# Attention in 128x32 TensorE tiles: three score banks with 512-wide exponentials, two double banks with 1024-wide maxima, one set of key tiles, loops written out

**Trace summary.** The page is one execution under the profiler, slowest core; times in us unless marked ns, Lnnn a source line. Parts: engine busy times, 40 slices in busy tenths (PEclk is TensorE's granted clock), DMA queues, the critical chain, the costliest instruction groups (busy, mean ns, idle before and its releaser), DMA issues.

```text
span 1874.5 us, 52622 instructions
## 1 busy us (share of the span) xinstructions
PE 1755.1 (94%) x21489; PEld 753.9 (40%) x21489; DVE 1413.3 (75%) x2890; ACT 1136.2 (61%) x1341; POOL 42.9 (2%) x61
## 2 busy tenths in 40 slices
PE   3488899999999999999999999999999988999998
PEld 2357413444444444444344444444444243333343
DVE  5886898999999999999899999999999044022020
ACT  2323106777777777777677777777777954454533
POOL 0300300000000000000000000000000000000000
PEclk9799658999999999999999999999999998999999
DMA  6303610000212000021100021100000041000000
GB/s 194 112 1 74 171 30 10 11 2 11 60 38 46 2 11 2 23 59 44 31 2 11 4 51 38 43 22 6 7 2 2 2 130 73 1 11 11 0 12 12
DMA packets 58718, 64.26 MB, mean 34 GB/s; under 512 B 9722, under 2 KB 54524, under 8 KB 57980
## 3 DMA queue, kind: packets, MB, share of 16 engines
q1 hardware_dynamic: 55948, 57.78, 12.1%
q0 software_dynamic: 768, 2.10, 0.3%
q10 hardware_dynamic: 1776, 1.14, 0.3%
HBM read 48.15 MB, written 12.65 MB: 32 GB/s over the span
## 4 chain that ended last, share of the span: by engine, by line
PE 70%; DVE 21%; issue 4%; ACT 3%; DMA 1%; DVEq 0%; SPq 0%; ACTq 0%
PE pv_ps L1184 16%; PE mx_ps L1149 16%; PE sc_ps L1172 16%; DVE mp L912 15%; PE sc_ps L1032 11%; PE mx_ps L1032 5%; PE pv_ps L1032 3%; ACT PX L606 2%; DMA CK<-in_ctx 1%; DVE bn L760 1%; DVE xnew L773 1%; PE mx_ps L1191 1%; DVE tmp L764 0%; DVE X L768 0%; ACT sq_junk L508 0%
## 5 line engine op out<-in xcount | busy, mean ns | idle before, releaser
L912 DVE TENSOR_REDUCE mp<-mx_ps 128x1 f32<-128x512 f32 (+1 forms) x2048 | 1169.0, 627 | 61.0 <-PE mx_ps L1149 52.1
L606 ACT ACTIVATE PX<-sc_ps 128x1024 f32<-128x1024 f32 (+1 forms) x928 | 897.5, 1020 | 301.1 <-PE sc_ps L1172 301.0
L1149 PE MATMUL mx_ps<-KM,QS 96*32 96x512 bf16 (+1 forms) x8192 | 699.1, 374 | 20.0 <-DVE mp L912 12.8
L1172 PE MATMUL sc_ps<-QS,KX 99*32 99x512 bf16 x7360 | 560.6, 381 | 8.3 <-ACT PX L606 4.7
L1184 PE MATMUL pv_ps<-PX,Vg 128*32 128x512 f32 (+1 forms) x3712 | 483.9, 595 | 0.4 <-ACT PX L606 0.4
L1149 PEld LDWEIGHTS mx_ps<-KM,QS 96*32 96x32 bf16 x8192 | 223.3, 96 | 475.8 <-DVE mp L912 281.8
L1172 PEld LDWEIGHTS sc_ps<-QS,KX 99*32 99x32 bf16 x7360 | 193.1, 97 | 247.9 <-issue 76.5
L634 ACT ACTIVATE GE<-sc_ps 128x1024 f32<-128x1024 f32 x128 | 124.0, 1021 | 89.9 <-PE sc_ps L1032 89.9
L1184 PEld LDWEIGHTS pv_ps<-PX,Vg 128*32 128x32 f32 (+1 forms) x3712 | 110.0, 110 | 65.0 <-issue 1.6
L1032 PE MATMUL sc_ps<-UT,w1b 64*128 64x512 f32 x512 | 127.4, 616 | 3.6 <-ACT GE L634 3.6
L1015 DVE TENSOR_TENSOR Z<-pv_ps,CB 128x512 f32<-128x512 f32 x8 | 5.5, 692 | 122.0 <-PE pv_ps L1032 122.0
(11 more groups left out here) (153 smaller groups left out, 846.9 us busy)
## 6 DMA issues: line engine op xcount, KB each, us to landing
QS<-q_parts SPq DMA_DIRECT2D x96, 64.0 KB, 2.2
KM<-k_parts SPq DMA_DIRECT2D x28, 192.0 KB, 3.6
KX<-k_parts SPq DMA_DIRECT2D x28, 192.0 KB, 3.3
KM<-k_parts SPq DMA_DIRECT2D x28, 128.0 KB, 3.5
KX<-k_parts SPq DMA_DIRECT2D x28, 128.0 KB, 3.3
k_parts<-PB SPq DMA_DIRECT2D x12, 256.0 KB, 3.0
q_parts<-PB SPq DMA_DIRECT2D x12, 256.0 KB, 3.2
k_parts<-CP SPq DMA_DIRECT2D x3, 832.0 KB, 6.0
```

Of the source, the lines that this page charges most:

```text
L606: act.activation(PX[kt % PR][0:r, 2 * p:2 * p + 2, :], sc_ps[p][0:r, :, :], ACT.Exp, scale=D ** -0.5).then_inc(exp_done, 1)
L912: v.reduce_max(mp[:, q, c:c + 1], ring_bank(("m", qb, kt, k))[:, 0:width(c)], AX).then_inc(mx_red, 1)
L1149: ins = pe.matmul(ring_bank(("m", qb, kt, k))[n * QR:n * QR + QR, 0:width(c)], QS[qj][0:SR, h, at:at + QR], KM[0:SR, h, c * CH:c * CH + wi ...
L1172: ins = pe.matmul(sc_ps[p][n * QR:n * QR + w, h % 2, :], KX[0:SR + 3, h, at:at + w], QS[qb][0:SR + 3, h, :], start=True, stop=True)
```

**Old kernel.**

| what | before |
|---|---|
| median time of 3 runs | 1904.67 us |
| profiled execution, its own time | 1876.35 us |
| its span | 1874.5 us |
| TensorE busy | 1755.1 us, 94% |
| VectorE busy | 1413.3 us, 75% |
| ScalarE busy | 1136.2 us, 61% |
| from 350 to 800 us: TensorE, VectorE, ScalarE busy | 446.9, 429.1, 331.7 us of 450 |
| granted clock of that stretch | 1.00 |

**Task.**

```python
def _L1_xattn_ref(x, context, w_qkv, w_proj, b_proj):    # 16 heads of 16
    qkv = (x @ w_qkv.T).reshape(B, N, 3, H, D).transpose(2, 0, 3, 1, 4)
    q, k, v = (qkv[0], qkv[1], qkv[2])                    # 2048 queries
    ...
    k = jnp.concatenate([extra_k, k], axis=2)             # 1601 + 2048 = 3649 keys
    v = jnp.concatenate([extra_v, v], axis=2)
    attn = jnp.einsum('bhnd,bhmd->bhnm', q * scale, k).astype(jnp.float32)
    attn = jax.nn.softmax(attn, axis=-1).astype(dtype)
    out = jnp.einsum('bhnm,bhmd->bhnd', attn, v)
    return out.transpose(0, 2, 1, 3).reshape(B, N, C) @ w_proj.T + b_proj
```

**Modification.** Scores go one head at a time into three single banks (SB = 3) and each head has its own 512-wide exponential. The maxima go two heads at a time into a ring of two double banks, 1024 wide, 58 reductions a block; the last 65 keys of four query tiles share one bank of a span. The weighted values come after all four heads' scores. Maxima and scores read the same key tiles, KB0 or KB1 by turns of the group. PE waits for the memset of the values' ones before the first maxima. All hardware loops are written out. The score and maxima banks change places in the other layers (sc_ps for mx_ps and the reverse).

```diff
-        sc_ps = [ctx.enter_context(nc.psum_tensor(f"sc_ps{i}", [P, 2, 512], F32)) for i in range(2)]
+        sc_ps = [ctx.enter_context(nc.psum_tensor(f"sc_ps{i}", [P, 512], F32)) for i in range(SB)]
         pv_ps = ctx.enter_context(nc.psum_tensor("pv_ps", [P, 512], F32))
-        mx_ps = [ctx.enter_context(nc.psum_tensor(f"mx_ps{i}", [P, 512], F32)) for i in range(3)]
+        mx_ps = [ctx.enter_context(nc.psum_tensor(f"mx_ps{i}", [P, 2, 512], F32)) for i in range(2)]
...
-        KX = sb("KX", [P, G, KEYS], BF16, att)
+        KB1 = sb("KB1", [P, G, KEYS], BF16, att)
...
-        KM = sb("KM", [P, G, KEYS], BF16, att)
+        KB0 = sb("KB0", [P, G, KEYS], BF16, att)
...
+        WIDE = KEYS // CH
+        SPANS = [(c, t, j) for c in [*range(T // CH, WIDE), *range(T // CH)] for t in range(4) for j in range(G // 2)]
+        for j in range(G // 2):
+            SPANS.insert(16 + 16 * j, (WIDE, None, j))
+        LAST = KEYS - WIDE * CH
+        OPS = len(SPANS)
+        assert OPS == 2 * KT
...
+        for i in range(-2, BLOCKS):
+            for kt in range(NEGATE if i == -2 else 0, KT):
+                for k in range(2):
+                    ahead, n = m_op(i, kt, k)
+                    if 0 <= ahead < BLOCKS:
+                        ring.append(("m", ahead, n))
+                    if k == 0 and kt == 2 and i >= 1:
+                        ring.append(("out", i - 1, 0))
+                if kt == TURN and 0 <= i + 1 < BLOCKS:
+                    ring.append(("turn", i + 1, 0))
+        ring.append(("out", BLOCKS - 1, 0))
+        place = {slot: n for n, slot in enumerate(ring)}
+        def ring_bank(slot):
+            return mx_ps[place[slot] % 2]
...
         def run_slots(slot):
             for u in range(-2, U):
                 slot(-1, u)
-            with eng.Fori(0, LOOPED) as i:
...
+            for i in range(BODIES):
                 for u in range(U):
                     slot(i, u)
...
@@ gpsimd @@
+            pool.wait_ge(ck_out, 16 * 3)
+            pool.wait_ge(ph["b", "xs_ready"], 1)
+            pool.memset(KB[0][SR:SR + 32, :, :], 1.0).then_inc(ones_ready, 1)
+
+            pool.wait_ge(ones_ready, 1)
             pool.wait_ge(c_p2, NT)
             all_parts_out(pool)
-            pool.wait_ge(ck_out, 16 * 3)
-            pool.memset(KX[SR:SR + 32, :, :], 1.0).then_inc(fill_done, 1)
-            pool.wait_ge(fill_done, 1)
-            pool.memset(Vg[:, :, :, D:2 * D], 1.0).then_inc(fill_done, 1)
+            pool.memset(Vg[:, :, :, D:2 * D], 1.0).then_inc(vones_ready, 1)
...
@@ scalar @@
-                        for p in range(2):
-                            if p == 0:
-                                act.wait_ge(pv_mm, PV0 + step_of(kt, i) + 1)
-                            act.wait_ge(qk_mm, i * 2 * KT + 2 * kt + p + 1)
-                            act.activation(PX[kt % PR][0:r, 2 * p:2 * p + 2, :], sc_ps[p][0:r, :, :], ACT.Exp,
-                                           scale=D ** -0.5).then_inc(exp_done, 1)
+                    for h in range(G):
+                        n = (i * KT + kt) * G + h
+                        if h == 0 and px_free(kt, i) > 0:
+                            act.wait_ge(pv_mm, px_free(kt, i))
+                        act.wait_ge(qk_mm, n + 1)
+                        act.activation(PX[(KT * i + kt) % PR][0:r, h, :], sc_ps[n % SB][0:r, :], ACT.Exp,
+                                       scale=D ** -0.5).then_inc(exp_done, 1)
...
@@ vector @@
-                    v.reduce_max(mp[:, q, c:c + 1], ring_bank(("m", qb, kt, k))[:, 0:width(c)], AX).then_inc(mx_red, 1)
+                if t is None:
+                    v.reduce_max(mp[:, :, c].rearrange("p (t j s) -> p s t j", t=4, s=2)[:, :, :, j],
+                                 bank[:, :, 0:4 * LAST].rearrange("p s (t k) -> p s t k", t=4), AX).then_inc(mx_red, 1)
+                else:
+                    v.reduce_max(mp[:, t * G + 2 * j:t * G + 2 * j + 2, c], bank[:, :, :], AX).then_inc(mx_red, 1)
...
@@ tensor @@
+                for s in range(2):
+                    h = 2 * j + s
+                    for m in range(4):
+                        out_rows = slice(m * QR, m * QR + QR)
+                        if t is None:
+                            for tt in range(4):
+                                at = tt * P + m * QR
+                                ins = pe.matmul(bank[out_rows, s, tt * LAST:(tt + 1) * LAST], QS[qb][0:SR, h, at:at + QR],
+                                                KB[g % 2][0:SR, h, c * CH:KEYS], start=True, stop=True)
+                        else:
+                            at = t * P + m * QR
+                            ins = pe.matmul(bank[out_rows, s, :], QS[qb][0:SR, h, at:at + QR],
+                                            KB[g % 2][0:SR, h, c * CH:c * CH + CH], start=True, stop=True)
+                ins.then_inc(mx_mm, 1)
...
-                    for kt in range(KT):
-                        scores(g, qb, kt, 0)
-                        maxima(g, qb, kt, slice(0, 1))
-                        scores(g, qb, kt, 1)
-                        maxima(g, qb, kt, slice(1, 3))
-                        if kt:
...
-                            weigh(g, qb, kt - 1)
...
-                        maxima(g, qb, kt, slice(3, None))
...
-            with pe.Fori(1, NG - 1) as g:
-                group(g)
...
+            pe.wait_ge(vones_ready, 1)
+            for i in range(-2, BLOCKS):
+                if i >= 0:
                     pe.wait_ge(m_in, 16 * (i + 1))
+                for kt in range(NEGATE if i == -2 else 0, KT):
+                    for k in range(2):
+                        if i >= 0:
+                            scores(i, kt, k)
+                        ahead, n = m_op(i, kt, k)
+                        if 0 <= ahead < BLOCKS:
+                            maxima(ahead, n)
+                        if k == 0 and kt == 2 and i >= 1:
+                            turn_out(i - 1)
+                    if kt == TURN and 0 <= i + 1 < BLOCKS:
+                        turn_maxima(i + 1)
+                    if i >= 0:
+                        scores(i, kt, 2)
+                        scores(i, kt, 3)
+                    if i >= 0 and kt:
+                        weigh(i, kt - 1)
+                    elif i >= 1:
+                        weigh(i - 1, KT - 1)
```

More of the change, by code:

```diff
@@ L17 @@
 P = 128
-QR = P // 4
 T, C = 2048, 256
@@ L40 @@
 SR = SLOTS * D
+MR = 3
+QR = P // 4
 E, RK, FF = 8, 64, 1024
@@ L175, in build @@
         later = ExitStack()
+        rest = [sb(f"rest{u}", [P, 4 * P], F32, later) for u in range(U)]
         PB = sb("PB", [P, 3, 4, T], BF16, later)
         CP = sb("CP", [P, 3, CC, CT * P], BF16, later)
-        GB = sb("GB", [P, NT, C], F32, later)
-        rest = [sb(f"rest{u}", [P, 4 * P], F32, later) for u in range(U)]
+        GB = attn
         later.close()
+        sb("beside_rest", [P, U * 4 * P], F32, early)
         iota = sb("iota", [P, P], F32, early)
@@ L226, in build, with px_free, m_op @@
         block = ctx.enter_context(nc.Block())
[L229 to L245, removed]
+        Y0 = 1
+        BLOCKS = NG * NQ
+        def px_free(kt, i):
+            return KT * i + kt - PR + 1
+        WIDE = KEYS // CH
[5 more added lines that the diff above has]
+        assert OPS == 2 * KT
         LEAD = 4
-        def m_ops(kt):
-            at = range(M_OPS * (kt + LEAD) // KT, M_OPS * (kt + 1 + LEAD) // KT)
-            return [(1 + n // M_OPS, n % M_OPS) for n in at]
+        def m_op(i, kt, k):
+            n = 2 * (kt + LEAD) + k
+            return i + 1 + n // OPS, n % OPS
         NEGATE = KT - LEAD
@@ L258, in build, with wait_ring @@
         ring = []
-        for qb in range(NQ):
-            for kt in range(KT):
[L261 to L273, removed]
-            if kind == "m":
[L275 to L292, removed]
+        for i in range(-2, BLOCKS):
[12 more added lines that the diff above has]
+            return mx_ps[place[slot] % 2]
+        def wait_ring(pe, slot):
+            at = place[slot] - 2
+            if at < 0:
+                return
+            kind, i, n = ring[at]
+            if kind == "m":
+                pe.wait_ge(mx_red, i * OPS + n + 1)
+            elif kind == "out":
+                pe.wait_ge(norm_done, i + 1)
+            else:
+                pe.wait_ge(mrow_ready, i + 1)
         XT_AT = [6, 12, 18, 24]
@@ L306, in all_parts_out, with run_slots @@
                 eng.wait_ge(done, 16 * 6)
-        LOOPED = BODIES - 2
         def tile(i, u, ahead):
             t = i * U + u + ahead
-            if isinstance(i, int) and not 0 <= t < NT:
+            if not 0 <= t < NT:
                 return None
-            return t, (u + ahead) % U
-        def run_slots(eng, slot, enter=None, leave=None, mark=None):
+            return t, t % U
+        def run_slots(slot):
             for u in range(-2, U):
                 slot(-1, u)
-            if mark:
-                mark()
-            with eng.Fori(0, LOOPED) as i:
```

(229 more changed lines are left out.)

176 lines of the change are left out of this document (74 added, 102 removed).

**Effect.** Change in run time: +2.7%.

| what | before | after |
|---|---|---|
| the four times | 1876.3, 1876.5, 1904.7 and 1905.4 us | 1925.5 to 1928.4 us |
| profiled span | 1874.5 us | 1926.3 us |
| mean granted clock of the profiled execution | 0.96 | 0.94 |
| first exponential starts | 291.0 us | 333.4 us |
| last exponential starts | 1520.3 us | 1574.1 us |

The kernel became slower: ratio 1.0272, 95% interval 1.0252 to 1.0292, some 51 us.

What follows compares the result with a forecast made beforehand. VectorE was to leave the limit in steady attention blocks, leaving TensorE: from 1876 us, plus 15 for these, plus 8 for the last block, minus 30 for loops, prologue even, about 1870; predicted 1868 us, between 1825 and 1908.

Steps and rivals of the forecast that it cites:

- the other side of the reordering: Before attention: the maxima start later, behind the fill of the values' ones, losing as much as the 8 us VectorE gains.
- The loops written out: All hardware loops: writing them out removes their turns, up to 4.2 us in attention, minus 30 us for about fifteen.
- The start of attention: Prologue of attention: 8 us gained on VectorE, as much lost to its later start, so even.
- The steady blocks: Steady attention blocks: TensorE limits at 79 us a block against 77 to 78, plus 15 us in all.
- the two transposes put into the two-deep ring: Steady attention blocks: at each, TensorE waits for a whole 1.2 us maximum, then the evacuation; an estimated 3 us a block.
- the narrow spans: Steady attention blocks: 32 short matmuls in a row on TensorE add 1 us a block.
- The strongest way to the other side: Steady attention blocks: the two-deep ring hardly stalls, TensorE takes 76 us a block, 1825 us; faster by over 2% given 0.34.
- The last block: Last attention block, without maxima: ScalarE's four exponentials, 2.3 us a key tile, are not hidden under TensorE, plus 8 us.

**Why the prediction was wrong.**

The prediction gave 1868 us, between 1825 and 1908, most likely no difference, counted from 1876 us; measured were 1925 to 1928 us, 51 above that.

- **The main cause was put at nothing in the sum.** The change moves a GpSimd fill of 32 x 14596 bf16 ones from behind the projections to the start of the LoRA layer. It takes 12.40 us, and a VectorE tensor_scalar that takes 0.41 us otherwise ends only with it (12.4 us); the layer starts 8 us late. TensorE's granted clock has just fallen to 0.50 (1.2 GHz) in the gap between the layers, as it does in the kernel before, in whose profiled execution it is back at 1.00 by 110 us. Here TensorE is then idle for 8.58 us behind the fill, and the clock stays at 0.50 to the layer's end. That makes TensorE the limit of a layer that VectorE bounded at 2.4 GHz: 103 matmuls in 36 us in place of 167. With the fill put back alone the kernel took 1890 us at its lower level, 37 less than the changed kernel. With the fill left and 28 matmuls added that keep TensorE busy meanwhile it took 1897 to 1899 us in eleven of twelve executions. So about 8 us are the stall and 29 the clock. The same fill added to the kernel before took it from 1876 to 1913 us. The prediction named only the other side of the reordering, that the maxima wait for the fill of the values' ones; the step that failed is that the fill moved into the LoRA layer has no term in its sum, neither for what it holds there nor for the clock behind it, where the runs show 37 us.
- **The loops written out were mis-sized.** They were taken as minus 30 us, fifteen turns at 2 us, from one longest wait of 4.2 us. Written out alone in the kernel before they brought 9.5 us (1866.8 against 1876.3; 1895.6 to 1896.1 against 1905). Of these, some 7 us are two turns in attention (blocks of 82.7 and 79.6 us instead of 77.7); the first layer has only 0.7 to give (33.1 us with its loops, 32.3 without, from its first normalised tile to that of the LoRA layer).
- **The start of attention** was called even: 8 us gained on VectorE, 8 lost by starting behind the fill of the values' ones. The loss was right: the first maximum starts 9.7 us after the projections end, where it was 1.1, 8.6 us later. The gain was not there: from the first maximum to the end of the first set it took 72.0 us before and 71.4 after, and 6.4 us were lost in all. The error is in the pace. The forecast took 1.19 us for a wide maximum and 0.65 for one of 512 columns. Where VectorE limits, as here, 1024-wide maxima follow each other every 1.23 us (25 in 30.80 us), but the 512-wide ones already followed every 0.60 us (the weight loads that each one releases start at 208.14, 208.74 and 209.34 us). Per column that is no gain, although one wide maximum takes just the 1.22 us that were worked out.
- **The steady blocks came out as forecast**, 79 us against 77 to 78; measured 78.7 against 77.7, some 13 us in all where 15 were forecast. The forecast was 75 us of TensorE's work with the transposes themselves, 3 of waiting at the two transposes put into the two-deep ring and 1 for the narrow spans. The trace has 29 key tiles at 2.60 us, 75.4 us, and 3.5 us more in the three tiles around the transposes, where TensorE waits up to 1.1 us for a maximum; the narrow spans do not add, their two tiles are 0.3 us shorter together. The strongest way to the other side, hardly any stalls in the ring, did not come.
- **The last block**, bound by ScalarE's four shorter exponentials (2.34 us for the four, 2.3 was estimated), was forecast 8 us longer: 6.1.

Without the fill and with the loops at 9.5 us the terms of the prediction come to about 1890 us: 1876 + 15 - 9.5 + 8, and the kernel with the fill put back measured that. That they meet so closely is in part luck: the 6 us lost at the start of attention are missing, and the steady blocks and the last one came out 4 us below their terms.

The Trainium skill's page "SBUF — State Buffer", section "Who interferes with whom", says that VectorE in its two-port modes, which tensor_scalar can enter, and GpSimd lock each other out for a whole instruction, while a tensor_reduce never contends. The traces agree: 12.4 us for the tensor_scalar held by the fill, and no loss for the maxima that ran beside the fill of the second key tiles, 12.26 us long (14 of 1024 columns in 17.15 us, 1.23 each, as behind it). That this tensor_scalar runs in such a mode is not seen in a row.

**What to carry to other kernels.**

Before a GpSimd fill or copy is moved into a gap, look which VectorE instructions run there: a short one can be held for the fill's whole length, here a tensor_scalar 12 us for 0.41, while the maxima beside such a fill lost nothing. A stall of one engine is not over when it ends if TensorE was idle meanwhile: read the granted clock of the stretch behind it, since a layer that is not bound by TensorE at 2.4 GHz can become so at 1.2. And if a kernel's times fall into two levels, look for a stretch whose granted clock differs between them before comparing medians: here one layer's clock was worth 29 us, more than all that the change did in attention. And the pace of an instruction is best read where nothing but its own engine limits it: there the wider maxima brought nothing.

**What the runs showed of the hardware.**

The LoRA layer mostly keeps the clock at which it gets going. At 0.50 TensorE is busy without a gap and the clock does not rise; window of the kernel after (TensorE, weight loads, VectorE, ScalarE and GpSimd busy with their counts, then granted clock, DMA share, GB/s):

```profile
120.00:150.00 30.00, 30.00 (x86) 19.74 (x85) 16.22 (x79) 4.37 (x24) 0.00 (x0) 0.50 0.00 0
```

At 1.00 the same instructions leave it less busy (33.05 of 36 us in the kernel before) and the clock stays, with one exception in the runs: in one execution with the 28 added matmuls it was at 1.00 and fell back to 0.50 at 118 us. In every trace the clock falls in the gap between the layers, in which TensorE is idle for 5.6 us. In the kernel before it comes back (the same columns):

```profile
104.00:106.00 2.00, 1.96 (x9) 1.46 (x8) 0.00 (x0) 1.83 (x3) 0.00 (x0) 0.50 0.00 0
110.00:112.00 2.00, 1.41 (x10) 1.36 (x11) 1.27 (x7) 0.73 (x4) 0.00 (x0) 1.00 0.00 0
```

Behind this gap alone it can go either way: seven of the thirteen executions of the kernel before in one set took 1902 to 1906 us, six 1875 to 1877; what decides it is not shown. With the fill's further 8.58 us of idle time all eight executions (four of the changed kernel, four of the kernel before with such a fill) had the lower clock, 0.939 to 0.942 over the whole execution against 0.96. The Trainium skill's page "TensorE: Matmul & The Clock Gate", section "Part 1: The HAM clock gate (the "warmup" mystery)", has it that the default state is throttled and activity releases the throttle; in this layer, with small f32 matmuls behind each other, the 30 us of a busy TensorE shown here did not release it, nor did the rest of the layer, and the measurement decides. What in these matmuls keeps it down stays open. While TensorE did the 28 added matmuls of 128 columns, 8 us of work, it rose to 1.00, and by the times it then stayed up in eleven of twelve executions. The start of attention runs at 0.50 in both kernels as well (0.50 from 206.8 to 291.0 us before, with TensorE busy for 75.6 of 84.2 us, and from 251.4 to 333.4 after), so there the change neither loses nor gains clock.
